# Chunks of 512 rows handed from the first experts to the second attention inside one program

## The chip, the cores and the metric

The kernel runs on all 8 cores of one Trainium2 chip, four on each die. The cores exchange nothing: each computes the whole first layer and its own eighth of the second (16 of each 128 rows). The metric is device time in microseconds (us) of the slowest core. TensorE does the matmuls, VectorE (DVE), ScalarE (ACT) and GpSimd (POOL) elementwise work, SyncE (SP) issues most DMAs. Every engine runs its own list of instructions in order and waits on semaphores.

## What is computed

Two post-norm layers over 2048 rows of 128 elements, each an attention and a mixture of experts. This case lies between the first experts and the second attention.

```python
x = layernorm(x + L0_attention(x))        # 16 heads of 8, banded mask
x = layernorm(x + L0_experts(x))          # 8 experts, top 2
x = layernorm(x + L1_attention(x))        # 16 heads of 64, causal, no bias
x = layernorm(x + L1_experts(x))          # 32 experts, top 4, and a shared one

def L0_experts(x):
    p = softmax(x @ w_router); w, idx = top_k(p, 2)
    h = gelu(x @ w1[e] + b1[e]); out = h @ w2[e] + b2[e]    # for both e of idx
    return sum over both of w * out

def L1_attention(x):
    q, k, v = (x @ w.T for w in (wq, wk, wv))
    probs = softmax(where(causal, q k' / 8, -inf)); return (probs v) @ wo.T
```

Results must agree with float32, so most products are written as three matmuls of a high and a low part (hi x hi, lo x hi, hi x lo), which the helper `product` issues (L864 to L866).

## The kernel before

**First experts** (`layer0_experts`, L869). The 2048 rows of x lie in 16 tiles `x[:, t, :]`, and are also stored to DRAM as `x_rows`. Router, top 2 and slot numbers give, for 39 expert tiles of 128 slots, a list `source` of rows to gather and a list `target` of places to scatter to. DVE makes both from one signed number per slot (the sign tells the first from the second choice; L1238 to L1240 and L1278 to L1284; empty slots go to rows kept for that, `pad_rows`). POOL gathers a tile by an indirect DMA (L950), TensorE transposes it and computes up (L1025 to L1028), turn (L1035) and down (L1042 to L1050), DVE sums the two halves to `f_out` (L1267), and POOL scatters the tile to `z_rows` by an indirect DMA (L962). Indices are read from SBUF. At the end SP waits for all scatters and loads the rows back in order, eight plain DMAs of 256 KB (L937), two for each chunk c of four tiles (512 rows).

DVE then takes the chunks in turn: two multiply-adds for each tile (gate times row, L1309 and L1313), statistics (L1317, L1320), reciprocal and bias after ScalarE's square root (L1148). ScalarE writes the centred x (L1151), TensorE transposes it (L972), ScalarE copies it out (L1088). The program part ends with a boundary that all engines cross together (L922).

**Second attention** (`layer1_attention`, L1485). Wq and Wk are multiplied per head while the rows are on their way (`wqk`, L1449, 32 matmuls). In the set-up the own 16 rows of each tile are selected (L1578), transposed and split into high and low parts, and qk = own x wqk is computed for 16 heads: 48 matmuls (three for a head) with 256 moving columns, the own rows of all 16 tiles. Splits: `a_wqk` L1687 and L1727, `a_x` L1694 and L1733, `a_qk` L1699 and L1736, `a_rows` L1703 and L1741.

The attention runs as 72 **units** (`UNITS1`): a unit is one tile of 128 keys against one block of 512 columns (32 own rows by 16 heads). The blocks come in the order 1, 0, 2 to 7; block m has (m+1) x 2 units. A unit: scores, three matmuls of 512 columns into a bank of PSUM (L864, with a mask matmul L1637 at the diagonal), two exponentials on ScalarE (L1711 to `p_hi`, L1712 to `probs`), `p_lo` on POOL (L1570), and three units later the sums, three matmuls (L1650 to L1653). The shift of the exponential needs the maximum of every row first: `rows`, a matmul with its mask (L1610, L1612) and a maximum on DVE (L1748); `peak` and `shift` turn them into a row of qk (L1753, L1622, L1758). At a block's end come `denominator` (L1660, and the reciprocal L1773) and `mix`.

**What sets the order.** `layer1_steps()` (L1356) writes one list of steps, and TensorE, ScalarE and DVE each go through that list and do their part of each step. Before it, the set-up is done for all rows. Row maxima are spread by a pace so that a block's are done two units before its first. Three banks take scores in turn. SP loads wv's first row and the weights of the second experts (`f_w`, two DMAs of 3328 KB, L1476) when the own rows have been selected; POOL casts their `owner` part in unit 30, and DVE subtracts wv's first row (L1761) in the first turns.

## Time and profile before

| | us |
|---|---|
| median of 3 runs | 736.18 (735.67 to 737.2) |
| the profiled execution | 733.5 |
| its span, slowest core (core 3) | 731.3 |
| spans of cores 0 to 7 | 722.9, 729.2, 729.2, 731.3, 730.4, 725.0, 723.4, 725.9 |

Stages of core 3: first attention to 300 us, router 300 to 336, 39 expert tiles 336.5 to 471.9, rows back and norm 472 to 499.3, set-up of the second attention to 520.8, units to 668.5, second experts to the end. TensorE is busy 594.5 us of the span (81%), VectorE 433.3, ScalarE 381.9, POOL 287.6.

The rows of a timeline give the start in us, the duration, the engine and line, the operation with its tiles, the shape and how often it ran in a row; behind it, in square brackets, for how long the engine had been idle and what ended that. The clock in the table by stretches is TensorE's granted clock as a share of 2.4 GHz.

### The profile page before, as it was taken

What the parts mean: (1) busy time and instruction counts of PE and PEld (TensorE: products, weight loads), DVE (VectorE), ACT (ScalarE), POOL (GpSimd) and SP (SyncE); (2) the same over time, 40 slices, a digit from 0 to 9 for tenths busy, and PEclk for the clock granted to TensorE, in tenths of its full rate; (3) what the DMA queues carried; (4) which work ended last, traced back from release to release, by engine and by line L of the source; (5) the groups of instructions that cost most, each with busy time, mean ns of one, the idle gap of its engine ahead of it and who ended that gap; (6) DMA issues with size and microseconds to landing.
All of it is one profiled execution on the core that took longest, in us unless ns stands there. A gap on an engine that the chain in (4) does not pass through costs nothing. (4 is left out here: it accounts for less than half of the span.)

```text
span 731.3 us, 11189 instructions; the slowest of 8 cores (722.9 to 731.3 us)
## 1 busy us (share of the span) xinstructions
PE 594.5 (81%) x3488; PEld 432.0 (59%) x3488; DVE 433.3 (59%) x1288; ACT 381.9 (52%) x831; POOL 287.6 (39%) x325
## 2 busy tenths in 40 slices
PE   4695999999999987615987888926689899999796
PEld 1463656656566654514876776815456676677585
DVE  5069766966889963586453343466678764522334
ACT  2644478657856568572433343337334455574642
POOL 6000222322334348204564555400144576684351
PEclk9869899999999999756999899955798999999898
DMA  3202000200020340321111112142900000000000
GB/s 100 57 2 57 1 1 1 60 1 2 1 58 2 112 145 1 103 72 26 37 45 34 37 40 36 35 115 67 336 1 1 1 0 1 0 1 2 0 1 8
DMA packets 20075, 29.23 MB, mean 40 GB/s; under 512 B 2386, under 2 KB 14164, under 8 KB 19252
## 3 DMA queue, kind: packets, MB, share of 16 engines
q1 hardware_dynamic: 17524, 23.41, 11.2%
q0 software_dynamic: 2496, 5.12, 2.8%
q8 instruction: 31, 0.51, 0.3%
q14 instruction: 24, 0.20, 0.1%
HBM read 20.59 MB, written 3.74 MB: 33 GB/s over the span
## 5 line engine op out<-in xcount | busy, mean ns | idle before, releaser
L659 DVE CUSTOM_DVE_ANT_0 ps<-ps,const 128x384 f32<-128x384 f32 (+1 forms) x256 | 133.7, 565 | 32.0 <-PE ps L500 31.2
L608 ACT ACTIVATE a_probs<-ps 128x384 f32<-128x384 f32 (+1 forms) x256 | 110.2, 484 | 67.3 <-PE ps L518 66.4
L1570 POOL TENSOR_TENSOR a_p_lo<-a_probs,a_p_hi 128x512 fp32r<-128x512 f32 x72 | 88.7, 1236 | 73.0 <-ACT a_probs L1712 71.7
L518 PE MATMUL ps<-a_q_st,a_k_own 128*128 128x384 f32 (+1 forms) x256 | 93.2, 385 | 5.1 <-DVE a_row_max L659 5.0
L500 PE MATMUL ps<-a_k_own,a_q_st 128*128 128x384 f32 (+1 forms) x256 | 88.6, 368 | 9.7 <-DMA a_k_own<-a_k_st 4.9
L439 POOL TENSOR_SCALAR_AFFINE_SELECT a_probs<-a_probs 128x512 f32<-128x512 f32 x60 | 40.1, 669 | 128.1 <-ACT a_probs L608 128.1
L1711 ACT ACTIVATE a_p_hi<-ps 128x512 fp32r<-128x512 f32 x72 | 41.4, 574 | 75.4 <-PE ps L866 51.2
L518 PEld LDWEIGHTS ps<-a_q_st,a_k_own 128*128 128x128 f32 x256 | 47.6, 191 | 38.5 <-ACT a_probs L608 25.8
L443 POOL TENSOR_SCALAR_AFFINE_SELECT a_probs<-a_probs 128x512 f32<-128x512 f32 x60 | 38.7, 644 | 70.2 <-ACT a_probs L608 70.2
L1748 DVE TENSOR_REDUCE a_row_max<-ps 128x1 f32<-128x512 f32 (+3 forms) x80 | 47.9, 607 | 28.8 <-PE ps L1610 17.4
L500 PEld LDWEIGHTS ps<-a_k_own,a_q_st 128*128 128x128 f32 x256 | 48.8, 195 | 23.5 <-ACT a_vT L578 7.6
L1257 DVE TENSOR_TENSOR f_hT_lo<-ps,f_hT_hi 128x512 fp32r<-128x512 f32 x39 | 26.9, 691 | 57.7 <-ACT f_hT_hi L1133 43.0
L1127 ACT ACTIVATE f_hid<-ps 128x512 f32<-128x512 f32 x39 | 23.4, 599 | 72.3 <-PE ps L1028 41.1
L962 POOL DMA_INDIRECT z_rows<-f_out,f_target x39 | 38.6, 989 | 54.8 <-DVE f_out L1267 48.4
L534 PE MATMUL ps<-a_probs,a_v_pv 128*32 128x256 f32 (+2 forms) x704 | 53.0, 397 | 6.1 <-POOL a_probs L443 3.3
L950 POOL DMA_INDIRECT f_x_in<-x_rows,f_source x39 | 38.7, 991 | 37.0 <-DVE f_owner L1243 26.8
L1712 ACT ACTIVATE a_probs<-ps 128x512 f32<-128x512 f32 x72 | 41.0, 569 | 0.0
L1610 PE MATMUL ps<-a_x_hi,a_qk_hi 128*128 128x512 f32 (+3 forms) x80 | 32.8, 421 | 7.7 <-DVE a_row_max L1748 5.1
L659 DVE DVE_READ_ACCUMULATOR2_ANT a_row_max<- 128x1 f32 x256 | 36.3, 142 | 0.0
L1046 PE MATMUL ps<-f_w,f_hT_hi 128*128 x156 | 29.3, 312 | 6.9 <-ACT f_hT_hi L1133 6.9
L1773 DVE RECIPROCAL a_rec<-ps 128x512 f32<-128x512 f32 x8 | 26.9, 3358 | 7.3 <-PE ps L1660 7.3
L1650 PE MATMUL ps<-a_p_hi,a_rows_hi 128*128 128x512 f32 x72 | 30.2, 419 | 0.0
(307 smaller groups left out, 1375.7 us busy)
## 6 DMA issues: line engine op xcount, KB each, us to landing
f_w<-in_ffn SPq DMA_DIRECT2D x2, 3328.0 KB, 22.0
a_k_own<-a_k_st SPq DMA_DIRECT2D x16, 256.0 KB, 4.3
f_raw<-in_w SPq DMA_DIRECT2D x2, 2048.0 KB, 12.5
f_rows<-z_rows SPq DMA_DIRECT2D x8, 256.0 KB, 5.7
...
f_x_in<-x_rows,f_source POOLq DMA_INDIRECT x39
z_rows<-f_out,f_target POOLq DMA_INDIRECT x39
```

The costliest lines, as they stand in the source:

```text
L439: nc.gpsimd.affine_select(out=pr[:, :, 0:P], in_=pr[:, :, 0:P], compare_op=ALU.is_gt, fill=0.0, base=0, pattern=[[0, G0], [1, P]], channel ...
L443: nc.gpsimd.affine_select(out=pr[:, :, 2 * P:], in_=pr[:, :, 2 * P:], compare_op=ALU.is_ge, fill=0.0, base=0, pattern=[[0, G0], [-1, P]], ...
L500: nc.tensor.matmul(bank[:, 0:(hi_t - lo + 1) * P], q_st[:, g % QB0, t * P:(t + 1) * P], k_own[:, b, a, lo * P:(hi_t + 1) * P], start=True, ...
L518: nc.tensor.matmul(ps[:, score_bank(u), (lo - kb + 1) * P:(hi_t - kb + 2) * P], k_own[:, b, a, kb * P:(kb + 1) * P], q_st[:, g % QB0, lo * ...
L534: last = nc.tensor.matmul(ps[quadrant(a), OUT_BANK + o % 2, u % TB * P:(v % TB + 1) * P], v_pv[:, b, kb, a, :], probs[:, (g * T + kb) % PB ...
L608: nc.scalar.activation(probs[:, (g * T + kb) % PB0, a, cols], ps[:, score_bank(u), cols], ACT.Exp, scale=SCALE0).then_inc(s_exp, 1)
L659: nc.vector.tensor_tensor_reduce(out=sc, in0=sc, in1=chip.const[:, CONST_MASK + (lo - t + 1) * P:CONST_MASK + (hi_t - t + 2) * P], scale=1 ...
L950: nc.gpsimd.indirect_dma_start(out=x_in[:, n % NG, :], out_offset=None, in_=x_rows[:, :], in_offset=bass.IndirectOffsetOnAxis(ap=source[:, ...
L1570: nc.gpsimd.tensor_tensor(p_lo[:, u % NLOW, lo:], probs[:, u % NRAW, lo:], p_hi[:, u % NPB, lo:].bitcast(F32), ALU.subtract).then_inc(s_p_ ...
L1711: nc.scalar.activation(p_hi[:, u % NPB, lo:], ps[:, SCORE_BANK + u % SCORE_BANKS, lo:], ACT.Exp, scale=SCALE1)
L1712: nc.scalar.activation(probs[:, u % NRAW, lo:], ps[:, SCORE_BANK + u % SCORE_BANKS, lo:], ACT.Exp, scale=SCALE1).then_inc(s_exp, 1)
L1748: nc.vector.reduce_max(row_max[:, t * HALVES1 + half, piece:piece + 1], ps[:, n % ROW_BANKS, 0:width], AX.X).then_inc(s_max, 1)
```

## The change

- `layer0_experts` no longer runs on its own. It returns its five lists (`Programs`) and `layer1_attention` runs each at the start of its own: no boundary of all engines between the two. What both need is kept in `Handed` (gates, `target`, the gathered rows, semaphores). `handed.over(engine)` waits for the last sum and for all stores of z; POOL, ScalarE, DVE and SP call it.
- z is stored by SP, tile by tile in slot order (39 plain DMAs of 64 KB). `target` is a copy of the slot numbers, and POOL gathers the rows back by 32 indirect DMAs, one for each tile and choice: 24 ahead of its first `p_lo`, the last 8 each behind the `p_lo` of units 0 to 7. The signed numbers, `pad_rows` and six small DVE operations ahead of the split of the third w2 go.
- Combining, norm, selection of the own rows, transposes, splits and qk are done in four chunks of 512 rows as steps of the same list: `fuse` (DVE: multiply-adds, statistics), `root` (square root, reciprocal), `centre` (ScalarE: x), `pick` (select the own rows), `turn` (transpose, split), `norm` (transposes, splits of x), `qk` (eight heads, 24 matmuls, twice a chunk). Chunk 0 stands ahead of the first unit, chunks 1 to 3 at units given by `CHUNK_AT`. The qk products have 64 moving columns instead of 256: 192 matmuls instead of 48.
- Each chunk's `root` uses the square root and the next step the exponential again. The maxima of a block wait until its chunk is there (`CHUNK_READY`).
- Two banks for scores until unit 30 (`WIDE_AT`), as bank 4 serves the chunks; `p_lo` has three buffers instead of four, `den` and `rec` one instead of two; `wqk` lies in the space of `owner`, so its casts move from unit 30 to 40. wv's first row is subtracted in unit 36. SP issues half of `f_w` as soon as z is stored, the router's and the other half when all chunks are combined.

```diff
-        with nc.Block() as block:
-            @block.sync
-            def _(sp):
...
+        def sync(sp):
...
+            for n in range(TILES0):
+                sp.wait_ge(s_out, n + 1)
+                sp.dma_start(z_rows[n * P:(n + 1) * P, :], out[:, n % NOB, :]).then_inc(s_out_dma[n % NOB], 16)
...
-                done(nc.vector.tensor_copy(signed[:, :], ids_found))
-                done(nc.vector.scalar_tensor_tensor(out=token[:, :], in0=ids_found, scalar=-1.0, in1=signed[:, :], op0=ALU.mult, op1=ALU.max))
-                nc.vector.tensor_scalar(source[:, :], token[:, :], 1.0, -1.0, ALU.max, ALU.add).then_inc(s_found, 1)
+            nc.vector.tensor_copy(source[:, :], ids_found).then_inc(s_found, 1)
...
+CHUNK_AT = {0: [("fuse", 1), ("root", 1)], 1: [("centre", 1), ("pick", 1)], 2: [("turn", 1), ("norm", 1)], 3: [("qk", 2)], 4: [("qk", 3)],
...
+WIDE_AT = 30
...
-    steps = []
+    steps = [(what, 0) for what in ("fuse", "root", "centre", "pick", "turn", "norm")] + [("qk", 0), ("qk", 1)]
...
+        steps += CHUNK_AT.get(u, [])
...
-        NPB, NLOW, NRAW = 5, 4, 2
+        NPB, NLOW, NRAW = 5, 3, 2
...
+                before.sync(sp)
+                handed.over(sp)
+                later.load_units(sp, 1)
+                sp.wait_ge(s_fused, 2 * T)
+                later.sync(sp)
+                later.load_units(sp, 0)
...
+                handed.over(pool)
+                for t in range(T - TB):
+                    for k in range(K0):
+                        back(t, k)
...
+                    if u < LATE_GATHERS:
+                        back(T - TB + u // K0, u % K0)
...
+                    elif what == "qk":
...
+                        mine = own_of(n // 2)
+                        for j, h in enumerate(range(H1)[heads_of(n)]):
+                            last = product(nc, ps[:, QK_BANK[n], j * OWN_COLS:(j + 1) * OWN_COLS], wqk_hi[:, h, :], wqk_lo[:, h, :], own_hi[:, mine], own_lo[:, mine])
+                        last.then_inc(s_qk, 1)
```

The order of instructions at three places. First ScalarE from the exponentials of unit 0 on, before (the two exponentials of units 0 to 3):

```order
351 L1711 ACT_TABLE_LOAD
352 L1711 ACTIVATE a_p_hi<-ps 128x512
353 L1712 ACTIVATE a_probs<-ps 128x512
354 L1711 ACTIVATE a_p_hi<-ps 128x512
355 L1712 ACTIVATE a_probs<-ps 128x512
356 L1711 ACTIVATE a_p_hi<-ps 128x512
357 L1712 ACTIVATE a_probs<-ps 128x512
358 L1711 ACTIVATE a_p_hi<-ps 128x256
359 L1712 ACTIVATE a_probs<-ps 128x256
```

and after, where the rows of L1744 are the square root of chunk 1, those of L1748 its centring, L1751 the copy of its selected rows:

```order
332 L1773 ACT_TABLE_LOAD
333 L1773 ACTIVATE a_p_hi<-ps 128x512
334 L1774 ACTIVATE a_probs<-ps 128x512
335 L1744 ACT_TABLE_LOAD
336 L1744 ACTIVATE ln_std<-ln_mv,eps 128x4
337 L1773 ACT_TABLE_LOAD
338 L1773 ACTIVATE a_p_hi<-ps 128x512
339 L1774 ACTIVATE a_probs<-ps 128x512
340 L1748 ACTIVATE x<-y,f_n_bias,ln_rstd 128x128 x4
341 L1751 ACTIVATE a_spread<-ps 128x128
342 L1773 ACTIVATE a_p_hi<-ps 128x512
343 L1774 ACTIVATE a_probs<-ps 128x512
```

Between the exponentials of units 0 and 1 the function changes to the square root and back, and the centring and a copy stand ahead of unit 2.

TensorE from the scores of unit 1 to those of unit 2, before:

```order
1836 L864 MATMUL ps<-a_qk_hi,a_x_hi 128x512
1837 L865 MATMUL ps<-a_qk_lo,a_x_hi 128x512
1838 L866 MATMUL ps<-a_qk_hi,a_x_lo 128x512
1839 L1610 MATMUL ps<-a_x_hi,a_qk_hi 128x512
1840 L1610 MATMUL ps<-a_x_hi,a_qk_hi 128x128
1841 L1612 MATMUL ps<-a_after_q,a_ident_bf 128x128
1842 L1610 MATMUL ps<-a_x_hi,a_qk_hi 128x512
1843 L864 MATMUL ps<-a_qk_hi,a_x_hi 128x512
1844 L865 MATMUL ps<-a_qk_lo,a_x_hi 128x512
1845 L866 MATMUL ps<-a_qk_hi,a_x_lo 128x512
1846 L1637 MATMUL ps<-a_after_k,a_ident_bf 128x256
```

and after, where L1609 selects the own rows of chunk 1 (`pick`), L1615 and L1622 are its `turn` and `norm`:

```order
1834 L1609 MATMUL ps<-x,const 32x128 x4
1835 L1661 MATMUL ps<-a_x_hi,a_qk_hi 128x256
1836 L1663 MATMUL ps<-a_after_q,a_ident_bf 128x128
1837 L865 MATMUL ps<-a_qk_hi,a_x_hi 128x512
1838 L866 MATMUL ps<-a_qk_lo,a_x_hi 128x512
1839 L867 MATMUL ps<-a_qk_hi,a_x_lo 128x512
1840 L1690 MATMUL ps<-a_after_k,a_ident_bf 128x256
1841 L1673 MATMUL ps<-a_ident_bf,a_neg_max 1x128 x4
1842 L1615 MATMUL ps<-const,a_spread 128x128
1843 L1622 MATMUL ps<-const,x 128x128 x4
1844 L865 MATMUL ps<-a_qk_hi,a_x_hi 128x256
1845 L866 MATMUL ps<-a_qk_lo,a_x_hi 128x256
```

The row maxima of the third block are gone from there; the selection and the transposes of chunk 1 stand in their place.

POOL from the last expert tiles on, before:

```order
212 L950 DMA f_x_in<-x_rows,f_source 128x128
213 L962 DMA z_rows<-f_out,f_target 4608x128 x7
214 L922 UNCONDITIONAL_BRANCH
215 L1560 UNCONDITIONAL_BRANCH
216 L1562 MEMSET a_row_max 128x128
217 L1564 MEMSET x 128x16
218 L1570 TENSOR_TENSOR a_p_lo<-a_probs,a_p_hi 128x512 x3
219 L1570 TENSOR_TENSOR a_p_lo<-a_probs,a_p_hi 128x256
```

and after:

```order
148 L974 DMA f_x_in<-x_rows,f_source 128x128 x39
149 L1574 DMA f_rows<-z_rows,f_target 128x128 x2
150 L1583 MEMSET a_row_max 128x128
151 L1574 DMA f_rows<-z_rows,f_target 128x128 x22
152 L1589 TENSOR_TENSOR a_p_lo<-a_probs,a_p_hi 128x512
153 L1574 DMA f_rows<-z_rows,f_target 128x128
154 L1589 TENSOR_TENSOR a_p_lo<-a_probs,a_p_hi 128x512
155 L1574 DMA f_rows<-z_rows,f_target 128x128
```

The scatters behind the tiles are gone, 24 gathers of rows come ahead of the first `p_lo`, and further ones between the `p_lo` of the first units.

## Rows read from the trace of the kernel before

**Rows 1.** table by stretches of core 3: us, then busy us (count) of each engine, clock

```profile
480.50:499.30 18.80, 6.53 (x16) 2.92 (x16) 14.06 (x72) 10.46 (x24) 0.00 (x0) 0.50 0.27 73
499.30:520.80 21.50, 14.60 (x98) 11.49 (x98) 16.48 (x30) 12.91 (x25) 0.33 (x2) 0.66 0.60 194
520.80:540.00 19.20, 17.03 (x79) 11.97 (x79) 12.32 (x24) 7.39 (x16) 8.53 (x7) 0.87 0.46 167
540.00:560.00 20.00, 17.77 (x70) 12.09 (x70) 15.44 (x19) 6.84 (x14) 8.29 (x8) 0.83 0.00 1
```

**Rows 2.** timeline of VectorE, core 3: start, us, line, operation, count, [idle before <-releaser]

```profile
337.21 0.20 DVE L1284 TENSOR_TENSOR f_target<-f_away,f_pad 128x40 uint32<-128x40 f32 x1
...
480.47 1.14 DVE L1309 SCALAR_TENSOR_TENSOR y<-f_rows,f_gates,x 128x128 f32<-128x128 f32 x4 [8.59 <-DMA f_rows<-z_rows]
...
483.35 0.37 DVE L1320 BATCH_NORM_AGGREGATE ln_mv<-ln_stats 128x2 f32<-128x6 f32 x4
...
540.44 3.36 DVE L1773 RECIPROCAL a_rec<-ps 128x512 f32<-128x512 f32 x1 [0.61 <-PE ps L1660]
```

**Rows 3.** timeline of POOL, core 3

```profile
331.05 1.20 POOL L950 DMA_INDIRECT f_x_in<-x_rows,f_source  x1 [26.78 <-DVE f_owner L1243]
...
472.39 0.97 POOL L962 DMA_INDIRECT z_rows<-f_out,f_target  x1 [0.27 <-issue]
```

**Rows 4.** timeline of ScalarE, core 3

```profile
484.49 1.65 ACT L1151 ACTIVATE x<-y,f_n_bias,ln_rstd 128x128 f32<-128x128 f32 x4 [0.45 <-DVE f_n_bias L1324]
...
513.53 1.28 ACT L1711 ACT_TABLE_LOAD   x1
...
537.72 0.60 ACT L1711 ACTIVATE a_p_hi<-ps 128x512 fp32r<-128x512 f32 x1 [1.27 <-PE ps L866]
...
559.69 0.60 ACT L1711 ACTIVATE a_p_hi<-ps 128x512 fp32r<-128x512 f32 x1 [0.79 <-PE ps L866]
...
573.10 0.60 ACT L1711 ACTIVATE a_p_hi<-ps 128x512 fp32r<-128x512 f32 x1 [0.98 <-PE ps L866]
...
589.03 0.60 ACT L1711 ACTIVATE a_p_hi<-ps 128x512 fp32r<-128x512 f32 x1 [0.72 <-PE ps L866]
```

**Rows 5.** timeline of TensorE, core 3

```profile
333.85 0.45 PE L1016 MATMUL ps<-const,f_x_in 128*128 128x128 f32 x1 [4.44 <-DMA f_x_in<-x_rows,f_source]
...
415.75 0.95 PE L1050 MATMUL ps<-f_w,f_hT_lo 128*128 x4
416.50 0.49 PE L1025 MATMUL ps<-f_b_tab,f_which 128*128 128x512 f32 x1
...
468.17 0.56 PE L1050 MATMUL ps<-f_w,f_hT_lo 128*128 x4
468.56 0.62 PE L1035 MATMUL ps<-const,f_hid 128*128 128x128 f32 x4
...
485.04 1.63 PE L972 MATMUL ps<-const,x 128*128 128x128 f32 x4 [10.29 <-ACT x L1151]
...
505.47 0.58 PE L864 MATMUL ps<-a_own_hi,a_wqk_hi 128*128 128x256 f32 x1 [0.41 <-DVE a_own_lo L1730]
...
512.59 0.28 PE L866 MATMUL ps<-a_own_hi,a_wqk_lo 128*128 128x256 f32 x1
515.42 0.59 PE L1610 MATMUL ps<-a_x_hi,a_qk_hi 128*128 128x384 f32 x1 [2.56 <-DVE a_qk_lo L1736]
...
520.80 0.80 PE L864 MATMUL ps<-a_qk_hi,a_x_hi 128*128 128x512 f32 x1 [0.77 <-DVE a_qk_hi L1758]
...
536.74 0.47 PE L864 MATMUL ps<-a_qk_hi,a_x_hi 128*128 128x512 f32 x1
```

**Rows 6.** DMA issues of core 3: tiles, queue, count, KB each, us to landing

```profile
out<-y SPq DMA_DIRECT2D x1, 128.0 KB, 1.8
...
f_w_router<-in_router SPq DMA_DIRECT2D x1, 16.5 KB, 7.1
...
f_w_router<-in_router SPq DMA_DIRECT2D x1, 4.0 KB, 2.4
```

1056 lines of the change are left out of this document (553 added, 503 removed).

## The prediction

> **What bounds the kernel now.** I read three views in this order: the table by stretches, the timeline between the last expert tile and the first unit, and the timeline of the unit loop, all of core 3, the slowest; the spans of all cores lie within 1.2%. The stretches [rows 1] show two regimes. From 480.5 to 499.3 us VectorE leads (14.06 of 18.8 us busy) at a TensorE clock of 0.50; from 499.3 to 520.8 TensorE, VectorE and ScalarE take turns on a chain. Ahead of them VectorE sat idle 8.59 us for the rows [rows 2]. These 49 us after the last tile are serial, and the change attacks them. From 520.8 on the unit loop keeps TensorE busy 17.03 of 19.2 and 17.77 of 20 us, and VectorE 12.32 and 15.44. The place to which the work moves is not free: TensorE has about 2.2 us of idle per 20.
>
> The serial chain: the last tile's scatter starts at 472.39 [rows 3]; the first combining multiply-add at 480.47 [rows 2]; x of the first chunk is centred from 484.49 [rows 4]; the transposes of the first of four chunks start at 485.04, those of the last are over by 499.3; the 48 products of 256 columns run from 505.47 to 512.9; the first matmul for a row maximum is at 515.42 and the first unit's scores at 520.80 [rows 5].
>
> **Expert loop.** Six small operations of VectorE leave the way to the first down product, some 0.9 us, the last of them at 337.21 [rows 2], and one ahead of the gather's indices with its wait, some 0.3 at the same size: **-1.2 us**, as that way is what TensorE waits for. From there POOL loses 39 scatters and SP gains 39 stores; neither sets the tiles' pace, since a gather and a scatter take POOL some 2.2 us (1.20 and 0.97 [rows 3]) and a tile 3.4 (135.4 us for 39). A loss is no more likely: SP is idle there.
>
> **The serial stretch.** The last tile's sum is there at 471.9. Its store of 64 KB must land; the nearest row is the output's store, 128 KB in 1.8 us [rows 6]: 474.1. Then POOL issues eight gathers for the first chunk. An indirect DMA takes it 0.97 and 0.27 of issue, 1.24 us; the first gather's 1.20 is the upper end. From a gather's start to the transposing matmul of its tile pass 2.8 us (331.05 to 333.85) [rows 3, 5]. Seven steps and a memset later the eighth starts at 483.0 and lands at 485.9 if nothing is in its way. But SP now issues 3.3 MB of weights at that moment too. A router table of 16.5 KB issued beside these loads landed after 7.1 us, one of 4 KB alone after 2.4 [rows 6]: a gather may be late by 0 to 4.7 us. I take 1.8, below the middle, since most of the load is through when the eighth is issued: 487.7. So combining starts 7.2 us later than before, but for one chunk instead of four: centring from +4.0 (484.49 less 480.47) to +5.7, 493.4; own rows selected, spread, transposed and split, 2.2 us (for four chunks 6.2, from 499.3 to 505.47): 495.6. Two groups of 24 narrow products, the clock at 0.50 as in that stretch: 24 x 0.19 = 4.5 and, as the clock comes up, 2.7: 502.8, low parts to 504.1. From the first row maximum to the first unit 5.4 us (515.42 to 520.80) [rows 5]: first unit at **509.5 instead of 520.8, -11.3 us**. Bounds: -13.1 with unhindered gathers, -8.4 with the full 4.7.
>
> **The narrow products.** Before: 48 of 256 columns. After: 192 of 64 columns, each with its own load of weights. No such shape runs in the trace. The nearest rows are groups of four products of 128 columns with fresh weights: the next group starts 0.39 us later at full clock (468.17 to 468.56), 0.098 each, and 0.75 later at half clock (415.75 to 416.50), 0.19 each [rows 5]. The lower bound is half of that, if columns alone counted: 0.049. I take 0.098, as a full load of weights stands ahead of each. The 144 of them that lie in the loop are 14.1 us of TensorE. The Trainium skill, in "TensorE: Matmul & The Clock Gate", section "Back-to-back issue gap", gives about 81 ns for a stream of load-and-multiply pairs at 128 columns, below the 98 of the row, and some 60 cycles (25 ns) for a lone multiply of up to 64 columns; by that lower figure the loop's sum would be 10.5 us smaller.
>
> **The unit loop, chunks 1 to 3.** Each chunk brings to VectorE 3.25 us of combining and statistics in one piece (480.47 to 483.72 [rows 2]) and some six splits and copies at 0.55 (16.48 us for 30 operations [rows 1]), about 7 in all; to ScalarE a square root with a table load of 1.28 us before and one after it, 1.65 of centring [rows 4] and six copies at 0.52 (12.91 for 25 [rows 1]), 7.6 in all; to TensorE 48 narrow products (4.7), four transposes (1.63 [rows 5]) and a few selections. They stand at fixed places between the units' own steps, and each engine works in order. I walked the lists by hand with these durations:
>
> - Units 0 to 6 (chunk 1). VectorE does 3.25 of combining before the maxima that the next set of scores needs; ScalarE loads two tables between the exponentials of units 0 and 1; TensorE waits at the selection in unit 1 for the centring, which stands behind an exponential, then for the copy of the spread; units 3 and 4 hold 24 narrow products each, partly at half clock (4.2 and 2.4); eight row maxima that chunk 1 held back come at once in unit 4 at VectorE's pace. The walk puts the scores of unit 6 at 31.7 us after those of unit 0; before it is 15.9 (520.80 to 536.74 [rows 5]). **+15.8.**
> - Units 6 to 14 (chunk 2), where VectorE has two reciprocals of 3.36 us [rows 2] with the combining between them: 33 against 22.0 (537.72 to 559.69 [rows 4]), **+11**, up to +13 with the maxima held back.
> - Units 20 to 27 (chunk 3): TensorE waits about 4 us at the selection and 2 at the transposes, and does 4.8 of narrow products: 26.8 against 15.9 (573.10 to 589.03 [rows 4]), **+10.9**, up to +11.8.
>
> POOL's last eight gathers stand behind p_lo of units 0 to 7, 1.24 us each beside 1.2 for a p_lo (8.53 us for 7 [rows 1]): 2.4, and a unit takes 2.66, so they are hidden; with units at 2 us they would cost 0.4 each, 3 in all. Two score banks instead of three until unit 30 let TensorE run one unit less ahead; what it waits for is inside the walk. The subtraction of wv's first row leaves unit 2 for unit 36, counted in the walk. All behind unit 36 is as before: nothing.
>
> **Sum**: -1.2 - 11.3 + 15.8 + 11 + 10.9 = +25.2 us. On the profiled execution (733.5, of which the span is 731.3) that is 758.7. The median of the runs is 736.18, 2.7 above it: 761.4, and I say **761**.
>
> **Rivals.**
> 1. *Only work counts, not waits* (half hidden). If the engines were elastic, the loop grew by TensorE's additions alone, 14.1 and 4.9 of transposes and about 1 of selections, 20, against 12.5 won: +7.5, 744 us. For it: TensorE has some idle in each unit. Against it: the order above.
> 2. *The loop swallows the work: faster.* Between 520.8 and 560 TensorE has 4.4 us idle, at that rate 3.3 more to 589; its granted clock is 0.87 and 0.83 there [rows 1], and denser work would bring 5.9 us back (19.2 x 0.13 + 20 x 0.17): room for 13.6. If a narrow product costs 0.06, the additions are 144 x 0.06 + 5.9 = 14.5, the loop grows by 0.9, and 736.2 - 12.5 + 0.9 = 725 us. It decides once the loop loses less than 12.5. Against it: VectorE, busy 15.44 of 20, gets 7 more per chunk in pieces for which others wait.
> 3. *The clock stays low.* If the waits for chunks bring the granted clock down to half whenever narrow products run, the groups of 24 cost 4.5 instead of 2.4: up to six groups, +13: 774, to 785 as scores grow dearer too.
> 4. *The loads hold the gathers.* By [rows 6] that is up to 4.7 us, 2.9 more than taken: 764. The Trainium skill, in "DMA: Bandwidth & Descriptors", section "SWDGE vs HWDGE vs iDMA", says that each DMA engine goes round between the queues that feed it, which would be the reason.
>
> **How the numbers follow.** As walked, with case 4 (750 to 772): 0.58. Half hidden (738 to 750): 0.20. Faster (716 to 735): 0.15. Low clock (above 772): 0.07. The range 738 to 775 leaves out the third and most of the last, 0.20. A measurement can tell 0.2% from no change, 1.5 us; that close only a loop comes that loses just what the stretch wins, 0.03, taken from the second case. Faster 0.15, same 0.03, slower 0.82.
>
> **What would show it.** On core 3 the first unit's scores at about 508 to 510 (after 513 the gathers are held). Groups of 24 narrow products in 2.4 us at full clock. The scores of unit 6 some 32 us after unit 0's, with table loads between the first exponentials and TensorE's idle released by the centring and by row maxima. From unit 28 on the old pace. I am wrong if the loop up to unit 28 lasts under 12 us longer than before, or if VectorE and ScalarE run so far ahead that the selections wait for nothing.

## The result, and the profile after

The changed kernel takes 772.88 us (median of 4 runs, 768.02 to 792.21), the kernel before 736.62: 4.7% slower, ratio 1.0472 with a 95% interval of 1.0408 to 1.0535. Forecast were 761 and a range of 738 to 775. The profiled execution spans 773.5 us on its slowest core. In some executions the cores of one die run at a lower clock, whatever the kernel: the one of 792.21 is such, and so is the profiled execution of the kernel before on cores 4 to 7 (0.846 to 0.871 where most other executions of it have about 0.90), so that its late last sum on core 7 (466.5 us, at a clock of about 0.8 in the expert loop) and the long units of cores 4 and 5 say nothing of the kernel. The page's line of the span and of the engines of after, and the table of cores:

```profile
span 773.5 us, 11526 instructions; the slowest of 8 cores (754.7 to 773.5 us)
...
PE 633.1 (82%) x3632; PEld 469.6 (61%) x3632; DVE 436.2 (56%) x1288; ACT 388.0 (50%) x842; POOL 278.5 (36%) x317
```

```profile
core 0: 773.5 us, clock 0.857
...
core 3: 761.7 us, clock 0.877
core 4: 756.0 us, clock 0.875
```

TensorE works 38.6 us more than before (594.5), the other engines about as long; the clock that it gets is lower. The loss is a difference of large terms. I follow core 3 again, as in the prediction; "units 0 to 6" is the time from the first exponential of unit 0 to that of unit 6, and all values are differences of starts in the timelines.

| core 3, us | before | after | difference | forecast |
|---|---|---|---|---|
| last expert tile's sum ends at | 471.9 | 442.3 | -29.6 | -1.2 |
| from there to unit 0 | 50.6 | 50.1 | -0.5 | -11.3 |
| units 0 to 6 | 15.2 | 38.6 | +23.4 | +15.8 |
| units 6 to 14 | 22.0 | 38.2 | +16.2 | +11 |
| units 14 to 20 | 13.4 | 16.3 | +2.9 | 0 |
| units 20 to 28 | 17.7 | 34.5 | +16.8 | +10.9 |
| unit 28 to the end | 140.5 | 141.7 | +1.2 | 0 |
| span | 731.3 | 761.7 | +30.4 | +25.2 |

The stretches of after on core 3, to be read against [rows 1] (us, then busy us and count of TensorE, its weight loads, VectorE, ScalarE, POOL, then the granted clock, the DMA engines' share and GB/s):

```profile
442.30:466.80 24.50, 2.82 (x32) 2.63 (x32) 6.64 (x25) 5.29 (x10) 16.35 (x18) 0.61 0.59 186
466.80:485.30 18.50, 12.56 (x62) 11.73 (x62) 2.96 (x6) 3.81 (x8) 6.61 (x7) 0.50 0.11 28
...
492.40:531.00 38.60, 29.30 (x124) 21.98 (x124) 13.81 (x36) 12.75 (x26) 11.36 (x11) 0.56 0.04 9
531.00:569.20 38.20, 29.06 (x133) 20.14 (x133) 22.59 (x41) 15.36 (x30) 12.56 (x11) 0.75 0.02 6
569.20:585.50 16.30, 14.14 (x62) 9.83 (x62) 12.81 (x19) 6.10 (x13) 7.13 (x6) 0.96 0.01 2
585.50:620.00 34.50, 28.38 (x132) 19.84 (x130) 19.85 (x39) 15.99 (x30) 9.85 (x8) 0.75 0.33 115
```

and the same units of before, cut at the same exponentials:

```profile
522.50:537.70 15.20, 13.03 (x66) 9.44 (x66) 10.44 (x21) 5.65 (x12) 7.41 (x6) 0.89 0.47 178
537.70:559.70 22.00, 19.77 (x77) 13.05 (x77) 17.24 (x21) 8.27 (x17) 9.11 (x8) 0.84 0.00 1
559.70:573.10 13.40, 11.75 (x56) 8.00 (x55) 10.33 (x13) 6.08 (x12) 7.68 (x7) 1.00 0.00 0
573.10:590.80 17.70, 15.93 (x72) 11.28 (x72) 12.97 (x17) 8.69 (x16) 9.57 (x8) 1.00 0.01 1
```

Units 0 to 28: TensorE busy 100.9 of 127.6 us, before 60.5 of 68.3. So 18.9 us more of idle and 40.4 more of work, of which the new instructions at full clock are about 19 (144 narrow products of 0.112, transposes, selections). The other 21 come with the lower clock, for the old matmuls and the new ones together: TensorE is busy 54.1 us of this stretch at half clock, before 10.1, and half of the difference is 22.

On core 0, the slowest, units 0 to 28 take 139.3 us instead of core 3's 127.6. The whole stretch there:

```profile
492.50:631.80 139.30, 112.57 (x448) 82.41 (x447) 68.05 (x134) 50.21 (x99) 41.01 (x36) 0.67 0.10 33
```

Core 0 runs the same instructions and TensorE idles 26.7 us as on core 3, but it is busy 112.6 instead of 100.9 us, at a clock of 0.67 instead of 0.72. So 11.7 us between two cores of one execution are clock alone. Cores 5 and 7 are like core 0 (139.2 and 139.3), the others like core 3 (127.6 to 129.3), and the slow three set the time. Why the clock differs between them stays open.

**The stretch between experts and units.** VectorE's last sum and first combining, and POOL's first, eighth and last gather before the units (compare [rows 2, 3]):

```profile
441.83 0.42 DVE L1265 TENSOR_REDUCE f_out<-ps 128x128 f32<-128x256 f32 x1 [0.57 <-PE ps L1068]
...
461.08 1.14 DVE L1797 SCALAR_TENSOR_TENSOR y<-f_rows,f_gates,x 128x128 f32<-128x128 f32 x4 [12.39 <-DMA f_rows<-z_rows,f_target]
```

```profile
446.12 1.00 POOL L1574 DMA_INDIRECT f_rows<-z_rows,f_target  x1 [27.36 <-DMA z_rows<-f_out]
...
454.78 0.94 POOL L1574 DMA_INDIRECT f_rows<-z_rows,f_target  x1 [0.27 <-issue]
...
474.24 0.95 POOL L1574 DMA_INDIRECT f_rows<-z_rows,f_target  x1 [0.27 <-issue]
```

The first gather starts 3.9 us after the last sum (2.2 forecast), the eighth 8.7 after the first (8.9), and combining 6.3 after the eighth (4.6). Then ScalarE on core 3, and on core 4 of the other die (compare [rows 4]):

```profile
465.11 1.65 ACT L1748 ACTIVATE x<-y,f_n_bias,ln_rstd 128x128 f32<-128x128 f32 x4 [0.44 <-DVE f_n_bias L1813]
...
477.97 0.60 ACT L1758 ACTIVATE a_x_hi<-ps 128x512 fp32r<-128x512 f32 x1 [9.26 <-remote]
```

```profile
467.64 0.60 ACT L1758 ACTIVATE a_x_hi<-ps 128x512 fp32r<-128x512 f32 x1 [0.51 <-PE ps L1622]
```

On core 3 ScalarE stands for 9.26 us in front of a copy whose input is there (the four transposes end at 469.2), and nothing of this core's own records ends that wait ("remote"). I call such a wait the stand-still. On core 4 the same copy waits 0.51. TensorE of core 3 stands too, in the middle of the narrow products, which depend on nothing new (compare [rows 5]):

```profile
469.12 0.39 PE L865 MATMUL ps<-a_own_hi,a_wqk_hi 128*128 128x64 f32 x1
469.32 0.40 PE L866 MATMUL ps<-a_own_lo,a_wqk_hi 128*128 128x64 f32 x1
469.54 0.40 PE L867 MATMUL ps<-a_own_hi,a_wqk_lo 128*128 128x64 f32 x1
...
475.30 0.40 PE L867 MATMUL ps<-a_own_hi,a_wqk_lo 128*128 128x64 f32 x1
477.23 0.21 PE L865 MATMUL ps<-a_own_hi,a_wqk_hi 128*128 128x64 f32 x1 [1.53 <-issue]
478.69 0.21 PE L866 MATMUL ps<-a_own_lo,a_wqk_hi 128*128 128x64 f32 x1 [1.25 <-issue]
480.15 0.41 PE L867 MATMUL ps<-a_own_hi,a_wqk_lo 128*128 128x64 f32 x1 [1.25 <-issue]
...
485.27 0.66 PE L1661 MATMUL ps<-a_x_hi,a_qk_hi 128*128 128x384 f32 x1 [1.50 <-DVE a_qk_lo L1827]
...
490.72 0.80 PE L865 MATMUL ps<-a_qk_hi,a_x_hi 128*128 128x512 f32 x1 [0.77 <-DVE a_qk_hi L1845]
...
517.11 0.28 PE L866 MATMUL ps<-a_own_lo,a_wqk_hi 128*128 128x64 f32 x1
517.22 0.28 PE L867 MATMUL ps<-a_own_hi,a_wqk_lo 128*128 128x64 f32 x1
```

What to see: a product of 64 columns starts 0.213 us after the one ahead at half clock (469.32 to 469.54) and 0.112 at full clock (517.11 to 517.22). One of 256 columns took 0.213 and 0.118. The narrow form costs about what the wide one costs, and there are four times as many. The stand-still ends some 3 us after the last gather ahead of the units.

### The profile page after: what moved, and what is told of

The parts are those of the page before. It is cut to its first block and busy times, and to the rows that moved or that the text cites. A ratio compares the mean times of both kernels' runs of the same rounds, so it can differ in the third digit from the quotient of the medians.

```text
span 773.5 us, 11526 instructions; the slowest of 8 cores (754.7 to 773.5 us)
## 1 busy us (share of the span) xinstructions
PE 633.1 (82%) x3632; PEld 469.6 (61%) x3632; DVE 436.2 (56%) x1288; ACT 388.0 (50%) x842; POOL 278.5 (36%) x317
## 5 line engine op out<-in xcount | busy, mean ns | idle before, releaser
L660 DVE CUSTOM_DVE_ANT_0 ps<-ps,const 128x384 f32<-128x384 f32 (+1 forms) x256 | 133.6, 563 | 33.8 <-PE ps L501 33.0
L501 PE MATMUL ps<-a_k_own,a_q_st 128*128 128x384 f32 (+1 forms) x256 | 90.2, 380 | 8.4 <-DMA a_k_own<-a_k_st 4.1
L1835 DVE TENSOR_REDUCE a_row_max<-ps 128x1 f32<-128x512 f32 (+3 forms) x80 | 47.3, 605 | 38.5 <-PE ps L1661 23.7
L974 POOL DMA_INDIRECT f_x_in<-x_rows,f_source x39 | 37.8, 970 | 76.1 <-PE ps L1034 46.6
L501 PEld LDWEIGHTS ps<-a_k_own,a_q_st 128*128 128x128 f32 x256 | 51.3, 205 | 20.9 <-ACT a_vT L579 6.5
L1661 PE MATMUL ps<-a_x_hi,a_qk_hi 128*128 128x512 f32 (+3 forms) x80 | 38.1, 499 | 23.0 <-DVE a_row_max L1835 18.5
L1255 DVE TENSOR_TENSOR f_hT_lo<-ps,f_hT_hi 128x512 fp32r<-128x512 f32 x39 | 27.0, 691 | 40.7 <-ACT f_hT_hi L1143 38.5
L1574 POOL DMA_INDIRECT f_rows<-z_rows,f_target x32 | 30.5, 953 | 35.4 <-DMA z_rows<-f_out 27.3
L1774 ACT ACTIVATE a_probs<-ps 128x512 f32<-128x512 f32 x72 | 40.9, 568 | 0.0
L1661 PEld LDWEIGHTS ps<-a_x_hi,a_qk_hi 128*128 128x128 f32 x80 | 19.1, 243 | 30.7 <-DVE a_row_max L1835 21.1
L865 PE MATMUL ps<-a_qk_hi,a_x_hi 128*128 128x512 f32 x72 | 33.3, 463 | 0.8 <-DVE a_qk_hi L1845 0.8
```

The lines of the kernel that those rows point to most:

```text
L501: nc.tensor.matmul(bank[:, 0:(hi_t - lo + 1) * P], q_st[:, g % QB0, t * P:(t + 1) * P], k_own[:, b, a, lo * P:(hi_t + 1) * P], start=True, ...
L660: nc.vector.tensor_tensor_reduce(out=sc, in0=sc, in1=chip.const[:, CONST_MASK + (lo - t + 1) * P:CONST_MASK + (hi_t - t + 2) * P], scale=1 ...
L1661: last = nc.tensor.matmul(ps[:, n % ROW_BANKS, 0:width], queries, x_hi[:, keys], start=True, stop=not diag)
L1774: nc.scalar.activation(probs[:, n % NRAW, lo:], ps[:, score_bank(n), lo:], ACT.Exp, scale=SCALE1).then_inc(s_exp, 1)
L1835: nc.vector.reduce_max(row_max[:, t * HALVES1 + half, piece:piece + 1], ps[:, n % ROW_BANKS, 0:width], AX.X).then_inc(s_max, 1)
```

## The experiments

Two theories stood at the start. *It is the work*: the narrow products and the chunks' steps take time wherever they stand. *It is the mixing*: the order makes engines wait and the clock falls with the waits. And a question of its own: where the 29.6 us of the expert loop come from. The times in the column "us" are medians; "stretch" is from the last expert sum to unit 0. Both it and the last sum are of one profiled execution. The table has the kernels at once; the sections behind it go through them.

| kernel | us | last sum, cores 0 / 3 / 4 / 7 | stretch, cores 0 / 3 / 4 / 7 | units 0 to 28, core 3 |
|---|---|---|---|---|
| before | 736 to 737 | 463.0 / 471.9 / 448.3 / 466.5 | 49.6 / 50.6 / 52.2 / 50.8 | 68.3 |
| after | 772.9 | 443.6 / 442.3 / 442.2 / 445.5 | 48.9 / 50.1 / 44.4 / 44.1 | 127.6 |
| b_stores | 708.8 | 443.7 / 445.2 / 445.4 / 443.7 | 50.3 / 50.3 / 50.8 / 50.1 | 68.9 |
| b_seq | 736.4 | 451.6 / 447.1 / 467.2 / 471.1 | 50.8 / 49.5 / 49.3 / 50.8 | 72.7 |
| b_gather | 739.1 | 443.0 / 442.3 / 444.1 / 441.9 | 75.6 / 75.2 / 78.2 / 82.0 | 72.7 |
| a_plain | 755.3 | 442.9 / 443.5 / 444.1 / 445.1 | 35.7 / 33.5 / 34.3 / 34.3 | 133.6 |
| a_loadlate | 769.5 | 442.9 / 443.7 / 443.5 / 444.2 | 47.2 / 49.3 / 40.9 / 40.7 | 135.3 |
| a_noroot | 770.4 | 442.9 / 442.0 / 442.0 / 442.9 | 46.6 / 50.4 / 44.1 / 45.0 | 127.4 |
| a_qk1 | 752.1 | 441.9 / 443.9 / 441.3 / 446.7 | 46.4 / 44.9 / 47.2 / 49.3 | 112.9 |
| a_fill | 771.8 | 441.5 / 442.3 / 441.7 / 444.0 | 41.3 / 43.6 / 56.9 / 58.3 | 123.6 |
| a_upfront | 783.1 | 444.5 / 443.7 / 440.8 / 444.0 | 128.9 / 130.5 / 112.2 / 114.8 | 67.4 |
| a_wide | 744.8 | 444.1 / 441.1 / 442.0 / 442.4 | 75.3 / 74.1 / 88.0 / 90.9 | 65.9 |
| a_spread | 773.3 | 444.1 / 443.4 / 440.7 / 443.4 | 47.4 / 48.1 / 43.5 / 46.4 | 124.0 |

### The expert loop: b_stores and b_seq

b_stores is the kernel before with SP's stores in place of POOL's scatters:

```diff
+                for n in range(TILES0):
+                    sp.wait_ge(s_out, n + 1)
+                    sp.dma_start(z_rows[n * P:(n + 1) * P, :], out[:, n % NOB, :]).then_inc(s_out_dma[n % NOB], 16)
...
-                    pool.wait_ge(s_out, n + 1)
-                    nc.gpsimd.indirect_dma_start(out=z_rows[:, :], out_offset=bass.IndirectOffsetOnAxis(ap=target[:, n:n + 1], axis=0),
-                                                 in_=out[:, n % NOB, :], in_offset=None).then_inc(s_out_dma[n % NOB], 16)
```

> The kernel before, in which SP stores each expert tile of z by a plain DMA in slot order, as after does, and POOL scatters nothing; the rest is as before, so the rows read back stand in the wrong order (the permutation is left out). Question: where do the 28 us come from by which the expert loop of core 3 is shorter after. Theory, the scatters hold the cores of the first die: the last tile's sum comes at 442 to 448 us on all eight cores (before 463 to 472 on cores 0 to 3, 446 to 448 on cores 4 and 5), core 3 gains 25 us or more up to the first unit; the whole gains less, 8 to 14 us, since cores 4 and 5 had no loss there and run the units at a clock of 0.81: 723 to 729. Rival, something else of the change (the six small operations of VectorE, the missing boundary) did it: last sums as before within 3 us, 735.

Measured: 708.82 us, ratio to before 0.9617 (0.9582 to 0.9653). All eight cores have their last sum at 442 to 445, and all end within 0.8% (700.4 to 706.1):

```profile
core 3: 705.0 us, clock 0.900
core 4: 706.1 us, clock 0.904
```

So the scatters are 26.7 of the 29.6 us by which the expert loop of core 3 is shorter after. The whole gains more than the theory had, 28 instead of 8 to 14: it took the clock of 0.81 in the units of cores 4 and 5 (units 36 to 71 took 64.2 us on core 4, 57.5 on core 3) for the kernel's.

b_seq keeps the scatters, but each writes 128 rows in a row:

```diff
-                nc.vector.tensor_tensor(target[:, :], away[:, :], pad[:, :], ALU.add).then_inc(s_found, 1)
+                nc.vector.scalar_tensor_tensor(out=signed[:, :], in0=route[:, ROUTE_TILE:ROUTE_ID], scalar=float(P), in1=pad_rows[:, 0:1].to_broadcast([P, COLS0]),
...
+                nc.vector.tensor_scalar(target[:, :], signed[:, :], float(PAD_ROW), None, ALU.subtract).then_inc(s_found, 1)
```

> The kernel before, POOL's indirect scatters kept, but with target rows in slot order (tile times 128 plus the partition), so that each scatter writes 64 KB in one place; the permutation is left out. It tells apart why the scatters slow the expert loop (without them 28 us were gone on core 3 and in the whole). Theory, the indirect DMA itself does it, by what POOL and its queue do for it: the last sums stay at 463 to 472 us on cores 0 to 3 and the whole at 733 to 739. Rival, writing rows to scattered places does it: last sums at 443 to 446 on all cores, the whole at 709 to 712.

Measured: 736.42 us, ratio 0.9987 (0.9962 to 1.0013), the time of the theory. The late cores are those of the second die: last sums at 447 to 452 on cores 0 to 3, 467 to 472 on cores 4 to 7. The spans follow:

```profile
core 3: 710.1 us, clock 0.906
core 4: 730.0 us, clock 0.900
```

The waits by line between 345 and 443 us (engine, tile, line, what ended the wait: total us, times, longest) show what it is. Before, core 3:

```profile
ACT f_hid L1127 <- remote: 20.0, 6, 3.9
DVE f_hT_lo L1257 <- issue: 14.3, 8, 3.0
ACT f_hid L1127 <- issue: 10.0, 4, 3.0
```

b_seq, core 7:

```profile
ACT f_hid L1127 <- remote: 21.9, 6, 4.5
DVE f_hT_lo L1257 <- issue: 10.0, 7, 3.0
```

b_seq, core 3, where the waits of that kind are short:

```profile
POOL f_x_in L950 <- issue: 8.6, 32, 0.3
PEld ps L1025 <- issue: 3.2, 7, 0.6
```

These are stops of 2 to 4.5 us in engines for which the profile shows no late input, six to ten of them on ScalarE alone, on the four cores of one die. They come with POOL's indirect DMAs (two for each tile) and not with where the rows go; with one for each tile and a plain store they are all but gone. The same kind of stop is the stand-still of after.

Which die has them is not a matter of the kernel. The runs of this case were made on four chips, the kernel before was run on each beside the others, and the late die is the same for all kernels of a chip (us, mean span of four cores, median over the executions of the kernel before). For the profiled executions of before and after that the table above begins with, no chip is recorded; their late die is the first.

| chip | before, cores 0 to 3 | before, cores 4 to 7 | stops seen on | kernels |
|---|---|---|---|---|
| 7 | 730 | 710 | cores 0 to 3 | a_upfront, a_noroot, a_loadlate (b_stores: next to none) |
| 8 | 731 | 713 | cores 0 to 3 | a_spread |
| 12 | 709 | 730 | cores 4 to 7 | b_seq, a_qk1, a_fill (a_plain: next to none) |
| 14 | 710 | 730 | cores 4 to 7 | b_gather, a_wide, a_wide_late |

What is late in such a stop (a semaphore's message, the engine's next instructions), and why one die of a chip has it and the other not, no record tells. The table also says what the change costs where the scatters cost little: on its four quiet cores the kernel before ends at about 710 us, and after, on cores 4 to 7, at 755 to 771.

### The gathers: a_plain, a_loadlate, b_gather

a_plain takes eight plain loads for the 32 gathers:

```diff
+                for c in range(NC):
+                    for k in range(K0):
+                        sp.dma_start(rows[:, k, tiles_of(c), :], plain[:, k, tiles_of(c), :]).then_inc(s_back[c], 16)
...
-                for t in range(T - TB):
-                    for k in range(K0):
-                        back(t, k)
```

> The changed kernel with eight plain loads by SP in place of the 32 indirect gathers (rows in slot order; the permutation is left out). Theory, the gathers cost the stretch: eight of them behind one another and late by the load, and on cores 0 to 3 the 9 us for which ScalarE and TensorE stand still between 468 and 480 us while POOL gathers. Without them combining starts at 452 to 454 instead of 461, and the first unit at 475 to 478 on all cores instead of 484 to 493; the whole is 757 to 763. Rival, the stand-still has another cause and stays: first unit at 484 on cores 0 to 3, the whole 765.

Measured: 755.34 us (ratio to before 1.0234, 1.0182 to 1.0286), 17.5 less than after and a little under the 757 to 763 of the theory. Unit 0 is at 477 to 479 on all cores, no engine stands still, the stretch is 33 to 36 us. So the gathers cost 10 us on the quiet die and 13 to 17 on the other.

a_loadlate moves one line, the first half of the later weights' load, behind the last combining:

```diff
+                sp.wait_ge(s_fused, 2 * T)
                 later.load_units(sp, 1)
-                sp.wait_ge(s_fused, 2 * T)
```

> The changed kernel with both halves of the later experts' weights loaded when all chunks are combined, none beside the first gathers. Theory, the load makes the eighth gather land 6.3 us after its start instead of 2.8: the first combining comes 3 to 4 us earlier (12.2 after the first gather instead of 15.0) and the whole is 2 to 4 us shorter, 769; the stalls of ScalarE and TensorE on cores 0 to 3 between 468 and 480 us stay, as no load runs there. Rival, the gathers by themselves are late: no change.

Measured: 769.54 us. The first gather starts at 446.12 on core 3, as in after, and the first combining comes 11.1 us behind it instead of 15.0:

```profile
457.25 1.14 DVE L1797 SCALAR_TENSOR_TENSOR y<-f_rows,f_gates,x 128x128 f32<-128x128 f32 x4 [8.55 <-DMA f_rows<-z_rows,f_target]
```

The mechanism is confirmed (3.8 us, of the bound of 4.7). On cores 4 and 7 the stretch is 3.5 us shorter; on core 3 the stand-still takes most of it (0.8 left). In the whole the 3.3 us lie within the runs' spread (766.98 to 773.66 against 768.02 and up).

b_gather is the first part of the change alone: b_stores, and POOL gathers all 32 tiles ahead of combining, the norm and set-up as before.

```diff
+                for t in range(T):
+                    for k in range(K0):
+                        nc.gpsimd.indirect_dma_start(out=rows[:, k, t, :], out_offset=None, in_=z_rows[:, :],
+                                                     in_offset=bass.IndirectOffsetOnAxis(ap=target[:, k * T + t:k * T + t + 1], axis=0)
+                                                     ).then_inc(s_rows[t // TB], 16)
```

> The kernel before with only the way of the rows changed: SP stores each tile in slot order, POOL gathers the 32 tiles of rows back (1.21 us each) ahead of combining, everything else as before, result complete. It is the first part of the change alone. Theory: the expert loop gains 25 to 28 us on the slower die, the gathers give back 20 of it (39 us of gathers where eight plain loads took 8.6, of which three chunks' combining, 11.7 us, hides some): first unit at 516 to 520 on core 3 instead of 522.5, and the whole 728 to 737. Rival, the stand-still of one die comes back during the gathers: its cores are 8 to 12 us later, 740 to 745.

Measured: 739.13 us (ratio 1.0024, 0.9995 to 1.0053), between the two forecasts: no difference that can be told from none. On cores 4 to 7, the late ones of this chip, what the loop wins is given back by the gathers (the stretch is 75 us even on the quiet cores, before 50) and by a stand-still (ScalarE waits 12.7 us "remote" on core 7). On cores 0 to 3, where there is little to win, the kernel ends at 728.6 to 731.0 us and the kernel before at about 710: 20 us lost.

### The units: a_noroot, a_qk1, a_fill, a_spread

a_noroot puts a copy in place of the square root of chunks 1 to 3 (`ACT.Identity` for `ACT.Sqrt`), which takes six table loads away.

> The changed kernel with a copy and bias in place of the square root for chunks 1 to 3, so that ScalarE loads no table inside the units (six loads of 1.28 us less; the scaling of these rows is left out of the result). Theory, these loads stand on the path, as exponentials and centring are waited for by TensorE: 4 to 9 us less, 765. Rival, VectorE and the products hide them: within 2 us.

Measured: 770.43 us, 2.5 less than after and inside the spread of the two (767.35 to 774.55 against 768.02 and up); units 0 to 28 on core 3 take 127.4 against 127.6. The rival holds: six table loads, 7.7 us, cost nothing that can be told. My walk had put them on the path.

a_qk1 leaves out two of three products of each head in chunks 1 to 3:

```diff
+                            if n < 2:
+                                last = product(nc, to, wqk_hi[:, h, :], wqk_lo[:, h, :], own_hi[:, mine], own_lo[:, mine])
+                            else:
+                                last = nc.tensor.matmul(to, wqk_hi[:, h, :], own_hi[:, mine], start=True, stop=True)
```

> The changed kernel with one instead of three matmuls for each head in the qk products of chunks 1 to 3 (high by high only; the two others are left out of the result): 96 narrow products less, all inside the units. Theory, each costs 0.213 us at half clock and 0.112 at full clock, as the trace of the changed kernel shows: units 0 to 28 are 11 to 20 us shorter (127.6 on core 3 now), the whole 755 to 762. Rival, TensorE waits for the others there anyway: under 4 us, 769 or more.

Measured: 752.1 us (ratio to before 1.0181, 1.014 to 1.0221), 20.8 less than after and under the 755 to 762 of the theory. Divided by 96 products that is 0.217 each, but this is not their own price: in the loop of core 3 of after five of the six groups of 24 run at 0.112 and one at 0.213, so that the 96 cost some 12 us there by themselves, and units 0 to 28 are 14.7 us shorter. On core 0, where three of the six groups run at half clock, it is some 16 by themselves and 24.1 in the loop. The rest is old work done at a higher clock (0.77 instead of 0.72 over the loop of core 3, 0.75 instead of 0.67 on core 0).

a_fill lets TensorE compute something while it waits:

```diff
+                        if n:
+                            for _ in range(6):
+                                nc.tensor.matmul(ps[:, SIDE_BANK, :], x_hi[:, 0:P], x_hi[:, 0:BANK], start=True, stop=True, skip_group_check=True)
+                        else:
+                            for _ in range(22):
+                                nc.tensor.matmul(ps[:, 3, :], chip.ident, chip.const[:, 0:BANK], start=True, stop=True, skip_group_check=True)
```

> The changed kernel with matmuls that nobody uses, put where TensorE waits: 22 of 512 columns of float32 before the first selection (it sits idle there for 22 us), six of 512 columns ahead of each of the three selections inside the units. Theory, the granted clock is low in the first units (0.56) because TensorE is idle before and between them: with fillers it is above 0.8, the groups of 24 products take 2.7 instead of 5.1 us, units 0 to 28 take 100 to 118 us instead of 127.6, and the whole is 745 to 763. Rival, the clock is low for another reason or the fillers only stand in the way: the whole is 772 to 780.

Measured: 771.76 us, the same as after in the slowest core, above the 745 to 763 of the theory. The cores tell more. On cores 0 to 3, the quiet ones here, it ends at 750.8 to 755.9 us, on the quiet cores of after at 754.7 to 770.6. On cores 4 to 7 the stretch is 57 to 58 us with the stand-still in it, on the late cores of after 47 to 51, and that takes the gain back; whether the fillers lengthen the stand-still is not shown. The stretches of core 3 show how far the fillers carry:

```profile
443.00:459.80 16.80, 16.80 (x63) 8.56 (x62) 3.05 (x7) 3.35 (x5) 11.93 (x14) 1.00 0.83 251
459.80:485.90 26.10, 20.66 (x90) 15.26 (x88) 11.52 (x37) 6.15 (x13) 11.14 (x12) 0.66 0.11 33
485.90:522.20 36.30, 28.81 (x130) 21.27 (x130) 13.85 (x36) 12.76 (x26) 12.16 (x12) 0.64 0.03 9
```

With fillers the clock stays at 1.00 (0.61 without); they stop and the chunk's steps come, and it is down to 0.66, in the first units 0.64 instead of 0.56. Units 0 to 28 take 122 to 128 us over the eight cores instead of 128 to 139: all cores are now where the faster ones of after were or below, and the theory's 100 to 118 is not reached. So a TensorE busy with wide matmuls keeps the clock, but it falls again in what runs between the fillers.

a_spread tells waits apart from work: chunk 3's steps two units apart, and the third score bank from unit 38 instead of 30.

```diff
-            20: [("fuse", 3)], 21: [("root", 3)], 22: [("centre", 3), ("pick", 3)], 23: [("turn", 3)], 24: [("norm", 3)], 25: [("qk", 6)], 26: [("qk", 7)],
-            28: [("own", 0)]}
+            20: [("fuse", 3)], 22: [("root", 3)], 24: [("centre", 3)], 26: [("pick", 3)], 28: [("turn", 3)], 30: [("norm", 3)], 32: [("qk", 6)], 34: [("qk", 7)],
+            36: [("own", 0)]}
```

> The changed kernel with the steps of chunk 3 two units apart (fuse at unit 20, root 22, centre 24, pick 26, turn 28, norm 30, qk 32 and 34) instead of one apart or in the same unit (20 to 26); two score banks until unit 38. The same work, but no engine has to wait for a step that another has only just begun. Theory, units 20 to 28 are long (34.5 to 40.5 us, before 17.7) for three causes of about one size: the work of the chunk, waits of TensorE for it, and the lower clock that comes of these waits. Spread out, only the work stays: units 20 to 36 take 42 to 46 us instead of 51.5 to 57.5 and the whole is 7 to 13 us shorter, 760 to 766. Rival, the length is the work's (narrow products and VectorE): 50 us or more, 770 to 773.

Measured: 773.31 us, just above the rival's 770 to 773. Units 20 to 36 take 51.5 us on core 3, as in after; over all cores it is 49.0 to 51.5 against 50.4 to 57.5, so the three slow cores of after gain 6 us there. Units 36 to 71, to which the own rows and the third bank have moved, take 61.3 instead of 57.3 on every core and give 4 of it back. The stretches of core 3 between units 20, 28, 36 and 44, and in the last row the part of them that ran at full clock before the clock fell:

```profile
590.10:615.50 25.40, 19.40 (x73) 12.72 (x72) 14.28 (x31) 13.13 (x24) 9.28 (x8) 0.80 0.45 156
615.50:641.70 26.20, 23.91 (x119) 19.85 (x118) 12.07 (x16) 10.61 (x23) 10.28 (x9) 0.80 0.00 1
641.70:659.30 17.60, 16.82 (x82) 12.30 (x81) 12.54 (x21) 8.52 (x17) 11.96 (x11) 1.00 0.00 1
...
608.40:628.90 20.50, 19.63 (x109) 14.91 (x109) 8.19 (x14) 13.00 (x29) 11.34 (x10) 1.00 0.08 26
```

In the middle one TensorE is busy 23.91 of 26.20 us and yet the clock is 0.80. In it lie the two groups of narrow products: the first runs at full clock (621.7 to 624.5); at 628.9 the clock falls to half, after 20.50 us in which TensorE was busy for 19.63, and the second group (from 629.1) takes 0.213 a product. The waits for the chunk's steps that I saw in after (2.7 us at the selection, 0.5 at the transposes) are gone, but TensorE idles no less between units 20 and 36 (8.3 us, after 7.5); it waits for row maxima and a denominator instead. The waits in front of the selections are not what makes these units long on core 3.

### All chunks ahead of the units: a_upfront, a_wide

a_upfront lets `CHUNK_AT` hold only `own` and puts the steps of the four chunks in front of the row maxima.

> The changed kernel with all four chunks ahead of the first unit: steps of chunks 1 to 3 are taken out of the units and stand in front of the row maxima, all 32 gathers ahead of the first p_lo; narrow products, two score banks and table loads stay. Theory, it is the mixing into the units that costs (waits and the clock at half between them): units 0 to 28 take 68 to 72 us instead of 127.6 on core 3, while the first unit comes at about 512 instead of 490.7, the 32 gathers of 1.21 us and the last chunk's chain; the whole is 725 to 742. Rival, the narrow products and two score banks cost: the loop stays at 90 us or more, 755 and over.

Measured: 783.14 us (ratio 1.0645, 1.0558 to 1.0732), slower than after. The theory held for the units, which take 67.4 us again, with two score banks. It failed for the stretch: unit 0 comes at 573 to 575 on cores 0 to 3 and not at 512, and at 553 to 559 on cores 4 to 7, where no engine stands still. A chunk by itself, from selection to selection, takes 23.7 us on core 3, and ScalarE's rows show where, the copies of the two groups of 24 products:

```profile
502.62 0.65 PE L1608 MATMUL ps<-x,const 128*32 128x128 f32 x8 [7.00 <-ACT x L1747]
...
526.30 0.66 PE L1608 MATMUL ps<-x,const 128*32 128x128 f32 x8 [7.00 <-ACT x L1747]
```

```profile
505.80 0.60 ACT L1757 ACTIVATE a_x_hi<-ps 128x512 fp32r<-128x512 f32 x1 [1.27 <-PE ps L1621]
...
512.60 0.60 ACT L1761 ACTIVATE a_qk_hi<-ps 128x512 fp32r<-128x512 f32 x1 [5.69 <-PE ps L867]
519.34 0.60 ACT L1761 ACTIVATE a_qk_hi<-ps 128x512 fp32r<-128x512 f32 x1 [6.14 <-PE ps L867]
```

6.8 and 6.7 us for a group: 5.1 of products at half clock and 1.6 in which the next group waits for the bank that ScalarE and VectorE still read. That is 13.5 of 23.7.

a_wide is a_upfront with the products of all own rows at once, 48 of 256 columns, at the end:

```diff
-        steps += [(what, c) for what in ("fuse", "root", "centre", "pick", "turn", "norm")] + [("qk", 2 * c), ("qk", 2 * c + 1)]
+        steps += [(what, c) for what in ("fuse", "root", "centre", "pick", "turn", "norm")]
+    steps += [("qk", n) for n in range(PAIRS1)]
...
+                            last = product(nc, ps[:, n, j * SQ:(j + 1) * SQ], wqk_hi[:, h, :], wqk_lo[:, h, :], own_hi[:, :], own_lo[:, :])
```

> The changed kernel with all four chunks ahead of the first unit and the qk products done once for all own rows: 48 of 256 columns instead of 192 of 64; stores by SP, gathers by POOL. It tells the price of the narrow form apart from that of doing the work in chunks. Theory: in the version with all chunks ahead, a chunk took 23.7 us on core 3, of which 13.5 were its two groups of narrow products; without them 10 to 11 us. So the last chunk is through at about 505, the products take 10 more (0.213 each at half clock), the first unit comes at 518 to 526 instead of 574, and the whole is 730 to 742 instead of 783. Rival, the chunks' own chains and the stand-still of one die weigh more than that: first unit after 540, 755 or more.

Measured: 744.83 us (ratio 1.0125, 1.0072 to 1.0178): 38.3 less than a_upfront, by the form of these products and their place behind all chunks, which the run does not part, but above the 730 to 742 of the theory. The stretch is 74 to 75 us on cores 0 to 3 (unit 0 at 515 to 519, a little sooner than the theory has it), but 88 to 91 on cores 4 to 7, where the stand-still is; they set the time. a_wide_late has both loads after the last combining:

> The same with both halves of the later experts' weights loaded after the last combining: 3 to 5 us less than with the load beside the gathers if that delays them, 728 to 737; nothing less if the chunks' chains are later than the gathers.

It measured 744.71 us, not the 728 to 737 expected, with unit 0 at 514 to 515 on cores 0 and 3 and 532 to 536 on cores 4 and 7. On the quiet cores the stretch is up to 4 us shorter (71 to 74), on the others, which set the time, it is not.

No version that leaves nothing of the computation out was faster than the kernel before. The nearest is b_gather, the way of the rows alone.

## Why the prediction was right, and where it was not

The sign and the size came out: +36 us measured in the median, +25 forecast, inside the range of 738 to 775. But 772.88 lies just above 772, where the prediction lets its case of the low clock begin, and the terms did not come out equally well.

- **Expert loop, -1.2: wrong.** The step "POOL loses 39 scatters and SP gains 39 stores; neither sets the tiles' pace" failed. I compared POOL's busy time with the tile's and took a queue that is not full for one that costs nothing. The trace of before had the sign of it: tiles of 2.8 us on core 5 and 3.5 on core 3 (the prediction has 3.4 for 135.4 by 39, which is 3.5), with waits for which no late input is shown. b_stores shows -27 on core 3 and -28 us in the whole. So the first unit's scores came at 490.7 and not at the 508 to 510 that the prediction names as its sign.
- **Serial stretch, -11.3: wrong in size, by terms.** From the last sum to the first scores I had 37.6 us; core 3 took 48.5. The store and POOL's start took 1.7 more, the gathers themselves 0.2 less, their lateness 1.7 more (3.5 of the bound of 4.7; a_loadlate gives that back), the step from combining to the products right to 0.1 us, the products 3.0 more, since both groups ran at half clock, and what is left, 4.6, is the stand-still, which I had no term for.
- **Narrow products, 0.098: the mechanism right, the size too low.** Measured 0.112 at full and 0.213 at half clock, nearly the price of a 256-column product (0.118 and 0.213). While a group runs, the weight loads are busy all the time (2.62 of 2.62 us at 607.1), as the prediction's reason has it. The Trainium skill's lower figure in "TensorE: Matmul & The Clock Gate", section "Back-to-back issue gap" (some 60 cycles for up to 64 columns, 25 ns), is for a multiply by itself; pairs of load and multiply took 112 ns here, and the trace decides.
- **Unit loop, +37.7: right in sign, too low, 59.3** on core 3 and 71 on core 0, which set the time. Rival 3, the clock, to which I gave 0.07, is part of the outcome: of 40.4 us more of busy TensorE on core 3 21 are clock, on core 0 12 more. Its mechanism was drawn too narrowly: not only the groups of narrow products ran slower (on core 3 five of six did not), but the old matmuls around them. And the walk's reasons were partly wrong: table loads cost nothing (a_noroot), more distance between the steps shortened nothing on core 3 (a_spread). The largest single share that a run shows is the number of narrow products (a_qk1: 14.7 us on core 3 and 24.1 on core 0 for two thirds of them), by themselves and by the clock that is lower with them.
- **Rival 4, loads that hold the gathers:** the lateness by the load is shown, 3.8 us between the first gather and the first combining on core 3. What the Trainium skill says in "DMA: Bandwidth & Descriptors", section "SWDGE vs HWDGE vs iDMA", that each DMA engine goes round between its queues, fits it.
- **POOL's last gathers hidden:** nothing speaks against it. Without them (a_plain) units 0 to 28 were not shorter (129 to 134 us, after 128 to 139).
- **From unit 28 on the old pace:** right, 141.7 against 140.5.

That the total came as near as it did is luck: on core 3 an unforeseen gain of 28 us and unforeseen losses of 11 and 22 nearly cancelled.
